# Two drives of a selective scan written by one VectorE instruction into two adjacent PSUM banks

**Profiler page.** The page is one execution under the profiler, slowest core; times in us unless marked ns, Lnnn a source line. Parts: engine busy times, 40 slices in busy tenths (PEclk is TensorE's granted clock), DMA queues, the critical chain, the costliest instruction groups (busy, mean ns, idle before and its releaser), DMA issues. The chain is left out here.

```text
span 1343.7 us, 19774 instructions
## 1 busy us (share of the span) xinstructions
PE 1149.6 (86%) x5800; PEld 871.7 (65%) x5800; DVE 1269.8 (94%) x1689; ACT 984.9 (73%) x1813; POOL 975.9 (73%) x511
## 2 busy tenths in 40 slices
PE   7738999799997989799888989799888989797885
PEld 7414566565665767687666767577666777676764
DVE  6898999989999999999999999999999998999993
ACT  1625666356664889888888888898898898987871
POOL 0216898878877578777878778787788777787885
PEclk8858999899998999899998999999899999999999
DMA  9994556755655677777767676768676676777761
GB/s 337 335 412 167 194 161 222 230 178 179 207 179 162 206 193 228 218 225 191 210 199 221 204 205 210 212 197 227 185 232 204 197 205 205 226 194 212 203 205 16
DMA packets 124506, 281.91 MB, mean 210 GB/s; under 512 B 16928, under 2 KB 66224, under 8 KB 124272
## 3 DMA queue, kind: packets, MB, share of 16 engines
q1 hardware_dynamic: 94240, 231.63, 52.8%
q0 software_dynamic: 29296, 45.88, 14.5%
q10 hardware_dynamic: 864, 3.15, 0.6%
HBM read 222.69 MB, written 61.57 MB: 212 GB/s over the span
## 5 line engine op out<-in xcount | busy, mean ns | idle before, releaser
L1126 POOL TENSOR_TENSOR scanbuf<-scanbuf,spreadbuf 128x1024 f32<-128x1024 f32 x255 | 652.9, 2560 | 239.0 <-DVE y L1200 229.2
L1210 DVE TENSOR_TENSOR_SCAN scanbuf<-scanbuf,state,y 128x512 f32<-128x512 f32 x384 | 468.8, 1261 | 0.0
L897 ACT ACTIVATE scanbuf<-region,am 128x512 f32<-128x512 f32 x512 | 340.3, 715 | 107.4 <-DVE scanbuf L1210 59.0
L1200 DVE TENSOR_TENSOR y<-region,spreadbuf 128x512 f32<-128x512 f32 x512 | 361.8, 750 | 0.0
L703 PE MATMUL y<-ident,scanbuf 128*128 128x128 f32 x2048 | 276.9, 280 | 64.6 <-POOL scanbuf L1126 64.2
L703 PEld LDWEIGHTS y<-ident,scanbuf 128*128 128x128 f32 x2048 | 239.2, 144 | 113.9 <-POOL scanbuf L1126 88.7
L659 PE MATMUL fh<-moebuf,wp 128*128 128x256 f32 x992 | 249.8, 397 | 33.3 <-ACT moebuf L909 32.3
L1137 POOL DMA_INDIRECT out<-moebuf,iy x124 | 226.2, 1824 | 38.9 <-issue 12.2
L659 PEld LDWEIGHTS fh<-moebuf,wp 128*128 128x128 f32 x992 | 189.3, 198 | 85.0 <-ACT moebuf L909 44.1
L1210 DVE TENSOR_TENSOR_SCAN scanbuf<-scanbuf,y 128x512 f32<-128x512 f32 x128 | 148.6, 1200 | 0.3 <-ACT scanbuf L897 0.3
L1114 POOL DMA_INDIRECT slot_inputs<-moebuf,slot x96 | 114.2, 1190 | 21.2 <-issue 20.8
(11 more groups left out here) (145 smaller groups left out, 1453.3 us busy)
## 6 DMA issues: line engine op xcount, KB each, us to landing
spreadbuf<-bc_rows SPq DMA_DIRECT2D x256, 512.0 KB, 4.9
wp<-in_packs SPq DMA_DIRECT2D x62, 514.0 KB, 5.3
moebuf<-slot_inputs SPq DMA_DIRECT2D x62, 258.0 KB, 5.1
wp<-in_packs SPq DMA_DIRECT2D x62, 257.0 KB, 4.9
slot_inputs<-gatedbuf POOLq DMA_DIRECT2D x17, 903.0 KB, 24.8
region<-in_x SPq DMA_DIRECT2D x4, 1024.0 KB, 9.1
xn_rows<-region SPq DMA_DIRECT2D x8, 512.0 KB, 11.8
xa<-in_x SPq DMA_DIRECT2D x8, 512.0 KB, 6.6
```

The source lines that it names most:

```text
L897: e = sa.activation(dA[q % DAR][:, i, :], delta[:, d, :], ACT.Exp, scale=am[:, at:at + 1])
L1126: gp.tensor_tensor(hC[q % 3], h[q % 3], Cb[k % 2], ALU.mult).then_inc(s_hC, 1)
L1200: dv.tensor_tensor(dBu[i][:, :], du[:, d, :], Bb[k % 2][:, i, :], ALU.mult).then_inc(s_dBu, 1)
L1210: dv.tensor_tensor_scan(h[q % 3][:, i, :], dA[q % DAR][:, i, :], dBu[i][:, :], 0.0 if first else state[:, at:at + 1], ALU.mult, ALU.add).t ...
```

**Old kernel.**

- time, median of 3: 1345.48 us (1345.42 to 1346.89)
- profiled execution, its own time: 1345.71 us
- its span from first to last instruction: 1343.7 us
- VectorE (DVE) busy: 1269.8 us, 94%, 1689 instructions
- TensorE (PE) busy: 1149.6 us, 86%
- ScalarE (ACT) busy: 984.9 us, 73%
- GpSimd (POOL) busy: 975.9 us, 73%

**Reference program.**

```python
deltaA = exp(einsum('bld,dn->bldn', delta, A))
dBu = delta[..., None] * Bm[:, :, None, :] * u[..., None]
def step(state, inp):
    dA_t, dBu_t, C_t = inp
    state = dA_t * state + dBu_t
    y_t = einsum('bdn,bn->bd', state, C_t)
    return (state, y_t)
...
x = x + attn(layernorm(x)) + ffn(layernorm(x))   # ffn: top 3 of 15 experts and a shared one
```

**Modification.**

`drive(q, 0)` and `drive(q, 1)` become one instruction with 1024 outputs per partition. Its first input is `du` repeated for both states, its output spans two PSUM banks that are now one tensor. It waits until both scans of the step before have ended, and it raises `s_dBu` by 2 at its end, so everything that waited for the first drive alone now waits for both.

```diff
-        y = [pb(f"y{i}") for i in range(4)]
+        y01 = ctx.enter_context(nc.psum_tensor("y01", [P, 2 * 512], fp32))
+        y = [y01[:, 0:512], y01[:, 512:1024], pb("y2"), pb("y3")]
...
-            def drive(q, i):
+            def drive(q):
+
                 c, p, g, d, k = place(q)
                 if g == 0:
                     dv.wait_ge(s_du, c * ND + d + 1)
-                if q % 2 == 0 and i == 0:
+                if q % 2 == 0:
                     dv.wait_ge(s_B[k % 2], (k // 2 + 1) * 16)
-                at_least(dv, s_h, 2 * q - 1 + i)
-                dv.tensor_tensor(dBu[i][:, :], du[:, d, :], Bb[k % 2][:, i, :], ALU.mult).then_inc(s_dBu, 1)
+                at_least(dv, s_h, 2 * q)
+                dv.tensor_tensor(y01[:, :].rearrange("p (n t) -> p n t", n=NS),
+                                 du[:, d:d + 1, :].to_broadcast([P, NS, TC]), Bb[k % 2], ALU.mult).then_inc(s_dBu, 2)
...
             for q in range(NQ):
                 c, r = q // 32, q % 32
-                drive(q, 0)
-                drive(q, 1)
+                drive(q)
                 scan(q, 0)
                 scan(q, 1)
```

**Estimate beforehand.** VectorE, busy 94% of the span, was taken to bound the scan loop. Terms of +13 and +2 us, less about 8 and 2 or 3 us, gave about +4 us: 1349.5 us, between 1338 and 1358.

**Outcome.** New time over old: 1.0162, so slower.

The kernel with the single drive takes 1368.78 us (median of 4, 1365.69 to 1369.61), against 1345.45 us before: a ratio of 1.0162, 95% interval 1.0142 to 1.0182. The change made the kernel about 23 us slower, 22 us by the ratio. The profiled execution took 1365.69 us, with a span of 1363.7 us; before it was 1343.7 us.

A forecast was written before the change was run, and what follows sets the result against it.

The forecast's parts named there:

- The drive and what waits for it: VectorE scan loop: the scan begins 1.25 us after the drive instead of 1.20, 256 times, +13 us.
- the drive behind a scan: VectorE scan loop: a drive directly behind a scan waits for both scans, up to 0.1 us in about 25 steps, +2 us.
- GpSimd ends earlier and gives back 8 us: GpSimd's product ends at about 3.75 us, stretching VectorE products less: 0.06 to 0.2 us in a quarter of steps, about 8 us back.
- Waits for TensorE take up 2 to 3 us: VectorE's waits for TensorE absorb 2 or 3 us more of the added time.
- The strongest way to the other side: GpSimd's earlier product end, up to 0.2 us in half the steps or more, outweighs lost overlap: about 1337 us; faster 0.28.

**Why the prediction had the direction and not the size.**

The prediction was 1349.5 us, in a range of 1338 to 1358. The kernel went from 1345.45 to 1368.78 us (ratio 1.0162, 1.0142 to 1.0182), outside the range.

**Main cause.** There are two costs, shown apart by runs. First, exposed waits: two short drives with all waits of the single one took 1357.7 us beside 1346.0, +12 us. Second, the length of the instruction: the single drive, with the same waits and 0.067 us less fixed cost a step, took 11 us more still (7 us by the ratios to the kernel before, as the two were not run side by side). That excess hangs on GpSimd's 220 indirect transfers: with these left out of both kernels, the single drive was 6.3 us faster than the two short ones (1329.8 against 1336.1 us). A transfer into the output that starts inside a drive ends about 1.45 us after the end of that one drive, and that end moved from 0.69 to 1.22 us after the drives begin.

**The drive and what waits for it: right for the scan, too small for the drive behind a scan.** The prediction put the single drive at 1.22 us and the scan's start at 1.25 us behind the drive's, from 1.20. The trace shows 1.22 and 1.26 us, so +14 us where +13 was said. A drive directly behind a scan now starts 1.36 us after that scan instead of 1.17 (medians), 33 times. That is +7 us where +2 was said; 4 us of it are idle gaps between the two. The same reckoning priced the wait of a scan for the second of two short drives at 0.12 us a step, and 0.13 us was measured. The Trainium skill, page "VectorE: DVE Perf Modes", section "The DRAIN you can't avoid", states for a chain of eight copies that a semaphore after each one cost nothing extra. If that held for these products too, the waits would have been free. This case's traces disagree, since the same two short drives let the scan begin 1.204 us after the first without the wait and 1.33 us with it, and the measurement decides.

**GpSimd ends earlier and gives back 8 us: wrong, and the step that failed.** The prediction compared two products, one released by the first drive (ended 3.95 us after the drives began) and one released by both (3.81 us), and concluded that a product released later ends earlier. The first of them stood behind a transfer, which ran from 608.80 to 610.65 us in the trace before and overlaps the 2.98 us recorded for the product from 610.08 us on:

```profile
608.80 1.85 POOL L1137 DMA_INDIRECT out<-moebuf,iy  x1 [0.17 <-issue]
```

Where GpSimd was idle as the drives began, the order is the other way round: 17 products released by the first drive ended 3.51 us after the drives began, 57 released by both 3.82 us (medians).

The prediction then took the delay from a release to the product's end from a step with nothing else on GpSimd and had every product end 3.75 us after the drive begins. In the trace after, 62 products found GpSimd idle and ended at just that, 3.75 us. But 168 of the 255 stood directly behind a transfer, and these ended 4.69 us after the drive began, in the mean; before it was 4.43 us (167 products), and 4.36 us (166) with two short drives and all waits of the single one. Over all products the median went from 3.91 to 3.93 us and the mean from 4.21 to 4.40 us. VectorE was not held up less but more: the drives' stretches beyond their normal length rose from 31 to 38 us.

What was missed is work that the diff doesn't touch. A GpSimd transfer into the output that started while drives were running took 1.85 us on average before and 2.43 us after, 54 and 50 times; one into the slots took 1.21 and 1.59 us, 38 times each. Transfers that no drive touched stayed where they were (1.69 and 1.66 us, 0.99 us both). An output transfer that started inside a drive ended 1.43 to 1.47 us after the end of that one drive in 51 of 54 cases before and 48 of 50 after, so it got through between two short drives, at 0.69 us, and was shut out until 1.22 us by a long one. The sum is 39 us more of transfers, and the product behind them starts its real work later and in turn holds up the next drive. Such a collision costs the single drive no more in itself: it ended 1.10 us after the product that had held it up (46 times), a short pair 1.16 to 1.17 us (48 times). Once the transfers are left out, a product in the single drive's kernel ends 3.76 us after the drive begins, as expected.

The Trainium skill, page "SBUF — State Buffer", section "Who interferes with whom", states that a VectorE instruction with two SBUF inputs contends with a GpSimd instruction that reads SBUF. The trace agrees for the product (a drive that began 0.46 us into one took 3.00 us instead of 1.22). The same section infers that a tensor_tensor leaves the generation of GpSimd's descriptors alone. The indirect transfers here were held by a tensor_tensor, 2.62 us beside one 1.22 us long. Which of its accesses held a transfer up, reading its row numbers or generating its descriptors, no run here shows.

**Waits for TensorE take up 2 to 3 us: mis-sized.** Idle gaps of VectorE in the loop fell by 8 us, and by 12 us without the new ones between a scan and a drive. On the other side the end, from the last drive on, became 4 us longer (28.8 to 32.8 us), which no term of the sum had; its cause stays open.

**The rival was not the one that was named.** The strongest way to the other side was that GpSimd's earlier end would outweigh the rest, for 1337 us. With two short drives and only GpSimd's release moved behind both, the kernel took 1347.5 us beside 1346.0, a ratio of 1.0006 (0.9986 to 1.0026), and the product's end stayed where it was (median 3.92 us after the drives began, 3.91 before). What did outweigh the rest, the longer transfers, was in neither the sum nor the rival.

**What the experiments' own forecasts missed.** A delay on VectorE was taken as time at the end. Giving only the scan its wait for both short drives added 32 us to the steps and 6 us to the kernel (1352.1 us); giving the short drives all waits of the single one added about 37 us and 12 us. Where VectorE is busy 94% and GpSimd's product ends just behind the scans, a wait partly replaces a collision: with all waits the drives' stretches fell from 31 to 19 us and VectorE's other products from 256 to 245 us.

**Covering the wait.** With the expert's two products moved between the single drive and the scan, in 62 of 256 steps, the kernel took 1351.1 us, 18 us less (16 us by the ratios). The same move with two short drives gave 2.8 us (1343.8 beside 1346.5 us). The move covers a wait of 0.13 us and also lets fewer output transfers start inside a drive (50 to 28); how the 15 us specific to the single drive divide between the two stays open.

**What to carry to other kernels.**

Merging two instructions saves one fixed cost, but what stands right behind it then waits for the whole: write down for both forms the time from start to start, with the wait in. When the trace shows that the instruction and another engine hold each other up, also look for the other engine's small work that used to slip in between the two halves, even if the diff doesn't name it. Here the merged form beat two short ones with the same waits only once that work was gone.

**What the runs showed of the hardware that was not expected.**

- An indirect transfer into the output that GpSimd issues near the start of a VectorE product with two SBUF inputs takes 1.92 to 2.05 us beside two such products of 0.69 us, and 2.62 us beside one of 1.22 us; alone it takes 1.58 us. It ends 1.43 to 1.47 us after the end of the one product in which it started (48 of 50 with the single drive, 51 of 54 with short ones).
- A drive held up by GpSimd's running product ends 1.10 us after that product when it is one instruction of 1.22 us, and 1.16 to 1.17 us after it when it is a pair.
- A wait of one VectorE instruction for the one just ahead costs 0.125 us behind a product that writes PSUM (0.602 to 0.727 us from start to start). Behind a scan the short drive started 1.17 us after the scan without the wait and 1.29 us with it, the single drive with it 1.36 us (medians of 33).
- Of 32 us of such waits, one in every step, 6 us reached the kernel's time; VectorE's drives and other products were stretched less in exchange.
